# Movement layers in slots of the third Chebyshev product, and the first order's update inside the cell messages

## The chip, the cores and the metric

The kernel runs on one core of a Trainium2 chip. The metric is the device time of one execution in microseconds (us). The time before is the median of 3 runs, 23649.29 us (23648.51 to 23660.73).

## The reference

A graph of 12500 nodes with 32 features and 200000 edges goes through two residual layers. The first is two Chebyshev convolutions of order 2 and a graph attention. The second is a spline convolution, whose edge coordinates are first moved by a small network on the nodes (stn1 to stn4).

```python
prop = lambda h: norm * segment_sum((h * norm)[src], dst)
X1 = -re_norm * prop(X0) + X0 * (re_norm - 1.0)
X2 = -2.0 * re_norm * prop(X1) + X1 * 2.0 * (re_norm - 1.0) - X0
h = relu(concat([X0, X1, X2]) @ W.T + b)          # twice, so four products

h = elu(spline_conv(ones, row, col, basis, idx, stn1_w, stn1_b))
h = elu(spline_conv(h, row, col, basis, idx, stn2_w, stn2_b))   # sum over edges / degree + b
h = elu(h @ stn3_w + stn3_b)
t = h @ stn4_w + stn4_b                                          # three numbers per node
new_pseudo = clip(pseudo + t[col] - t[row], 0, 1)
```

The spline coordinates do not depend on the Chebyshev layers. What takes stn2's sums to `t` (scale by the degree, bias, elu, stn3, elu, stn4) is called the movement layers here. Their result is first used in the attention.

## The kernel before

Node tensors lie in SBUF as 125 partitions by 100 tiles (LO, NT). Edges, sorted and padded, stand in groups of 8 chunks of 128 (GRP), 208 groups. The program is a sequence of phases; each is a block of one instruction stream per engine, and ends with a barrier of all engines (class Phase). Nothing of one phase overlaps the next. Inside a phase the order on each engine is as written, and engines wait for each other on semaphores.

The phases around the change, in order:

- `cell_messages` (L2077), named msg1, computes the messages of stn2. SP loads groups of 8 chunks into four buffers (L2117), VectorE scales them (`scale`, L2186 to L2197), TensorE transposes and multiplies (L2133, L2148), VectorE weighs the products (`weigh`, L2214 to L2230), and POOL scatters the rows to `msgs1` by indirect DMAs (L2254), 8 a group, from two buffers. All loops are loops of the machine (Fori); VectorE's body is four groups.
- `chebyshev` cheb01c (L996): the first order's update of X1 from the product's sums, which an earlier phase made; three instructions of VectorE on 125x3200.
- `store_scaled` cheb02s (L973): X1 times norm to the DRAM tensor `table`, by two DMAs of SP.
- `propagate` cheb02p (L838) with `messages`: the second product, and beside it the sums of stn2 into h2 and h2b.
- `movement` (L2581): `scale_bias_elu` elu2 (L1112), `node_linear` stn3 (L1015), elu3, `node_linear` stn4 into t4. A node_linear goes over 25 blocks of four tiles: VectorE copies (L1037), TensorE transposes (L1087), ScalarE copies (L1069), TensorE multiplies (L1095), VectorE adds the bias and stores (L1045, L1047).
- cheb02c, node_linear cheb0l, store_scaled cheb11s.
- `propagate` cheb11p without messages: the third product. Then cheb11c, cheb12s, the fourth product cheb12p, and so on to the attention.

In a product, for group n = 2t + b with buffer b: ScalarE copies the group's indices as soon as the buffer's last gather has landed (L870); POOL waits for that and for the product before the last, and issues 8 indirect gathers of 128 rows from `table` (L887); VectorE compares edge targets with a row of numbers to make one-hots (`hot`, L905) and, behind the product, adds 8 tiles from PSUM to the accumulator (`add`, L911, by add_tiles at L1149); TensorE multiplies (L950). VectorE's body is one pair of groups: hot, hot, add, add. These are machine loops too:

```python
                with dve.Fori(1, groups // 2) as t:
                    for b in range(2):
                        hot(t, b, False)
                    add(t, 0)
                    add(t, 1)
```

Of the kernel before, what the change touches and what calls it, by code (L numbers as in the profile page):

```python
# [7 lines left out]
ALU = mybir.AluOpType  # L8
# [829 lines left out]
def propagate(nc, g, name, rec, tmap, table, accs, messages=None):  # L838
# [5 lines left out]
    with Phase(nc, name) as ph:  # L844
# [8 lines left out]
        src = SourceSums(nc, g, ph, *messages) if messages else None  # L853
        with nc.Block() as block:
# [10 lines left out]
            def _(act):  # L865
# [8 lines left out]
                with act.Fori(1, groups // 2) as t:  # L874
                    stage(t, False)
# [20 lines left out]
            def _(dve):  # L896
# [29 lines left out]
                with dve.Fori(1, groups // 2) as t:  # L926
# [8 lines left out]
                    add(t, 1)  # L935
                src_add(groups - 1, 1)
# [5 lines left out]
            def _(pe):  # L942
# [14 lines left out]
                with pe.Fori(1, groups // 2) as t:  # L957
                    product(t, False)
# [14 lines left out]
def store_scaled(nc, g, name, h, scale, table):  # L973

    shape = [LO, NT, h.shape[2]]
    with Phase(nc, name) as ph:
        out = ph.sb("out", shape)
        made, stored = ph.sem("made"), ph.sem("stored")
        with nc.Block() as block:
# [8 lines left out]
            def _(sp):  # L988
# [4 lines left out]
                sp.wait_ge(stored, 32)  # L993

# [1082 lines left out]
def cell_messages(nc, g, name, table, cmap, w, F, FO, msgs):  # L2077
# [14 lines left out]
    with Phase(nc, name) as ph:  # L2092
# [16 lines left out]
        sent = [ph.pool_dma_sem(f"sent{b}") for b in range(2)]  # L2109
        with nc.Block() as block:  # L2110
            @block.sync
            def _(sp):
# [67 lines left out]
            def _(dve):  # L2180
# [61 lines left out]
                with dve.Fori(1, groups // DEEP) as t:  # L2242
# [178 lines left out]
def program(nc, x_in, src, dst, edge_attr, lam, cheb_W, cheb_b, gat_Wsrc, gat_bsrc, gat_Wdst, gat_bdst, gat_attn,  # L2421
            gat_bias, stn1_w, stn1_b, stn2_w, stn2_b, stn3_w, stn3_b, stn4_w, stn4_b, conv_w, conv_b, out):
    whole = ExitStack()
    with whole:
# [150 lines left out]
        with ExitStack() as c2:  # L2575
# [3 lines left out]
            cell_messages(nc, g, "msg1", cells1, cmap, w2[:, :, :].rearrange("i k o -> i (k o)"), HID, HID, msgs1)  # L2579

        def movement(nodes):  # L2581

            scale_bias_elu(nc, g, "elu2", nodes, HID, g.rdeg[:, :], b2[:, :])
            node_linear(nc, g, "stn3", nodes, HID, w3[:, :], b3[:, :], HID, nodes)
            scale_bias_elu(nc, g, "elu3", nodes, HID, None, None)
            node_linear(nc, g, "stn4", nodes, HID, w4[:, :], b4[:, :], 3, t4[:, :, 0:3])

        att2 = rec[:, :, ATT:ATT + 3]
        with ExitStack() as c1:
            for layer in range(2):  # L2590
                for order in (1, 2):
                    name = f"cheb{layer}{order}"
                    if layer or order == 2:
                        store_scaled(nc, g, name + "s", cat[:, :, (order - 1) * D:order * D], g.norm[:, :], table)
                    if layer == 0 and order == 2:

                        with ExitStack() as c3:
                            h2 = sb("h2", [LO, NT, HID], F32, c3)
                            with ExitStack() as c4:
                                h2b = sb("h2b", [LO, NT, HID], F32, c4)  # L2600
                                propagate(nc, g, name + "p", rec, tmd, table,
                                          [acc[:, :, :], cat[:, :, 2 * D:3 * D]],
                                          (slo, tms, msgs1, HID, [h2[:, :, :], h2b[:, :, :]]))
                            movement(h2[:, :, :])
                    elif layer:
                        propagate(nc, g, name + "p", rec, tmd, table, [acc[:, :, :]])
                    chebyshev(nc, g, name + "c", acc[:, :, :], cat, order)
                node_linear(nc, g, f"cheb{layer}l", cat[:, :, :], 3 * D, cheb_w[:, :], b_cheb[:, :], D,
# [77 lines left out]
```

## Time and profile before

| | |
|---|---|
| median of 3 runs | 23649.29 us |
| the profiled execution | 23667.1 us |
| its span, first to last instruction | 23665.3 us |
| busy: PE, DVE, ACT, POOL | 54%, 57%, 9%, 72% |
| mean granted TensorE clock | 0.563 |

PE is TensorE, DVE VectorE, ACT ScalarE, POOL GpSimd, SP SyncE. Times in the trace are counted from the span's start. Busy shares are averages over some thirty phases with different limits. An instruction's idle time before it is given in brackets, with what ended it; `issue` is idle time in which the engine waited for nothing that the profile shows.

### The profile page before, as it was taken

What the parts mean: (1) busy time and instruction counts of PE and PEld (TensorE: products, weight loads), DVE (VectorE), ACT (ScalarE), POOL (GpSimd) and SP (SyncE); (2) the same over time, 40 slices, a digit from 0 to 9 for tenths busy, and PEclk for the clock granted to TensorE, in tenths of its full rate; (3) what the DMA queues carried; (4) which work ended last, traced back from release to release, by engine and by line L of the source; (5) the groups of instructions that cost most, each with busy time, mean ns of one, the idle gap of its engine ahead of it and who ended that gap; (6) DMA issues with size and microseconds to landing.
All of it is one profiled execution on the core that took longest, in us unless ns stands there. A gap on an engine that the chain in (4) does not pass through costs nothing. (4 is left out here: it accounts for less than half of the span.)

```text
span 23665.3 us, 278070 instructions
## 1 busy us (share of the span) xinstructions
PE 12777.5 (54%) x63839; PEld 11466.1 (48%) x63840; DVE 13599.1 (57%) x34964; ACT 2155.3 (9%) x5199; POOL 17026.7 (72%) x16546
## 2 busy tenths in 40 slices
PE   2222666677655555666633333334655699983332
PEld 2222666677654444666533323334654697442222
DVE  8886777677766665444422222223666654238887
ACT  0000111111110000000000000000212122210000
POOL 5776777577767777777377767775777677747777
PEclk7665666555567776555555555555556555555555
DMA  5001100011111111111100020002111212667777
GB/s 182 3 3 63 57 14 14 14 41 41 41 44 47 47 47 40 37 37 37 18 13 13 12 14 13 12 12 14 29 29 29 28 29 83 190 197 225 227 227 206
DMA packets 905954, 1436.39 MB, mean 61 GB/s; under 512 B 415170, under 2 KB 604057, under 8 KB 879758
## 3 DMA queue, kind: packets, MB, share of 16 engines
q0 software_dynamic: 608256, 803.77, 15.0%
q1 hardware_dynamic: 297511, 630.68, 8.7%
q14 instruction: 137, 1.12, 0.0%
q8 instruction: 50, 0.82, 0.0%
HBM read 854.70 MB, written 586.40 MB: 61 GB/s over the span
## 5 line engine op out<-in xcount | busy, mean ns | idle before, releaser
L1733 POOL DMA_INDIRECT sum_rows<-corners,cells x1664 | 1898.0, 1141 | 734.1 <-issue 460.0
L887 POOL DMA_INDIRECT cheb11p_rows<-table,cheb11p_at x1664 | 1657.4, 996 | 860.6 <-issue 491.4
L2254 POOL DMA_INDIRECT msgs<-msg_out,msg_at x1632 | 1806.2, 1107 | 591.5 <-issue 515.6
L1700 POOL DMA_INDIRECT cell_s<-hold x1664 | 1717.7, 1032 | 645.4 <-issue 550.3
L2069 POOL DMA_INDIRECT cells<-toc_pay,toc_at x1664 | 1639.4, 985 | 664.5 <-issue 522.4
L809 POOL DMA_INDIRECT rec_d<-wide,recs x1664 | 1722.8, 1035 | 546.7 <-issue 514.4
L887 POOL DMA_INDIRECT cheb02p_rows<-table,cheb02p_at x1664 | 1691.4, 1016 | 575.4 <-issue 502.4
L887 POOL DMA_INDIRECT cheb12p_rows<-table,cheb12p_at x1664 | 1657.8, 996 | 584.5 <-issue 493.2
L1251 POOL DMA_INDIRECT att_rows<-table_fst,att_at x1664 | 1630.7, 980 | 510.7 <-issue 507.0
L584 POOL DMA_INDIRECT rec_s<-scats_rec,scats_at x1568 | 1586.0, 1011 | 522.4 <-issue 494.4
L1810 PE MATMUL sum_sums<-acc 128*125 128x32 f32 x3328 | 737.2, 396 | 1715.9 <-issue 1185.8
L1810 PEld LDWEIGHTS sum_sums<-acc 128*125 128x125 f32 x3328 | 714.4, 329 | 1739.7 <-issue 1739.7
L950 PE MATMUL cheb12p_sums<-cheb12p_rows,cheb12p_oh 128*125 128x32 f32 x3328 | 738.5, 397 | 1503.7 <-issue 742.8
L950 PE MATMUL cheb11p_sums<-cheb11p_rows,cheb11p_oh 128*125 128x32 f32 x3328 | 738.5, 397 | 1490.8 <-issue 730.5
L950 PEld LDWEIGHTS cheb12p_sums<-cheb12p_rows,cheb12p_oh 128*125 128x125 f32 x3328 | 714.5, 329 | 1527.7 <-issue 1527.7
L950 PEld LDWEIGHTS cheb11p_sums<-cheb11p_rows,cheb11p_oh 128*125 128x125 f32 x3328 | 714.5, 329 | 1514.8 <-issue 1514.8
L1149 DVE TENSOR_TENSOR acc<-acc,cheb12p_sums 125x32 f32 x1664 | 311.1, 187 | 1597.9 <-PE cheb12p_sums L950 1381.3
L1149 DVE TENSOR_TENSOR acc<-acc,cheb11p_sums 125x32 f32 x1664 | 311.2, 187 | 1597.7 <-PE cheb11p_sums L950 1388.8
L2148 PE MATMUL msg_pp<-w,msg_hT 128*128 x3264 | 1067.7, 499 | 289.1 <-ACT msg_hT L2170 269.0
L950 PE MATMUL cheb02p_sums<-cheb02p_rows,cheb02p_oh 128*125 128x32 f32 x3328 | 738.5, 397 | 866.2 <-issue 398.5
L950 PEld LDWEIGHTS cheb02p_sums<-cheb02p_rows,cheb02p_oh 128*125 128x125 f32 x3328 | 714.5, 329 | 901.4 <-issue 820.6
L2148 PEld LDWEIGHTS msg_pp<-w,msg_hT 128*128 128x128 f32 x3264 | 825.1, 260 | 514.0 <-issue 352.1
(441 smaller groups left out, 33294.6 us busy)
## 6 DMA issues: line engine op xcount, KB each, us to landing
corners<-wide SPq DMA_DIRECT2D x200, 1050.0 KB
cells<-fill_fill SPq DMA_DIRECT2D x96, 578.0 KB
msg_pay<-cells SPq DMA_DIRECT2D x204, 272.0 KB, 2.8
msgs<-fill_fill SPq DMA_DIRECT2D x208, 256.0 KB
cheb02p_msg_rows<-msgs SPq DMA_DIRECT2D x208, 256.0 KB, 2.7
rec_d<-fill_fill SPq DMA_DIRECT2D x104, 304.0 KB
toc_raw<-rec_d SPq DMA_DIRECT2D x104, 304.0 KB
fse<-att_rows SPq DMA_DIRECT2D x208, 144.0 KB, 1.8
```

Source lines behind the costliest of these rows:

```text
L584: pool.indirect_dma_start(table[:, :], bass.IndirectOffsetOnAxis(ap=at[b][:, c:c + 1], axis=0), rec[b][:, c, :], None, bounds_check=P * NC ...
L809: pool.indirect_dma_start(table[:, :], bass.IndirectOffsetOnAxis(ap=rec[:, j, SROWD:SROWD + 1].bitcast(I32), axis=0), pay[b][:, c, :], Non ...
L887: pool.indirect_dma_start(rows[b][:, c, :], None, table[:, :], bass.IndirectOffsetOnAxis(ap=at[b][:, c:c + 1], axis=0)).then_inc(got[b], 16)
L950: last = nc.tensor.matmul(sums[b][:, c, :], oh[b][:, c, :], rows[b][:, c, :], start=True, stop=True)
L1149: done = nc.vector.tensor_tensor(to, to, sums[c], op)
L1251: pool.indirect_dma_start(rows[b][:, c, :], None, table[:, :], bass.IndirectOffsetOnAxis(ap=at[b][:, c:c + 1], axis=0)).then_inc(got[b], 16)
L1700: pool.indirect_dma_start(table[:, :], bass.IndirectOffsetOnAxis(ap=rows(j), axis=0), cells(j), None, bounds_check=P * NC - 1, oob_is_err= ...
L1733: pool.indirect_dma_start(rows[b][:, c, 0:W], None, corners[:, :], bass.IndirectOffsetOnAxis(ap=cells[:, j, 0:1].bitcast(I32), axis=0)).th ...
L1810: last = nc.tensor.matmul(sums[b % 2][:, c, :], oh[b % 2][:, c, :], msg[b % 2][:, c, :], start=True, stop=True)
L2069: pool.indirect_dma_start(cells[:, :], bass.IndirectOffsetOnAxis(ap=at[b][:, c:c + 1], axis=0), pay[b][:, c, :], None, bounds_check=P * NC ...
L2148: last = nc.tensor.matmul(to, hT[b][:, c, :], win, start=True, stop=True)
L2254: pool.indirect_dma_start(msgs[:, :], bass.IndirectOffsetOnAxis(ap=at[b][:, c:c + 1], axis=0), out[b][:, c, :], None, bounds_check=P * NC - 1,
```

## The change

1. The phases cheb01c and cheb02s are gone. Their four instructions of VectorE stand in `cell_messages` after the half of its groups (`next_order` and a multiply by norm into acc), between two loops; SP's loop of loads is split likewise, and between its halves SP waits for the result and stores it to `table`.
2. The phases elu2, stn3, elu3 and stn4 are gone. A new class `Movement` does their work in the third product, in blocks of four tiles. There are 29 slots, one behind every sixth group. In slot s, block s gets scale, bias and the start of its elu, block s-1 the end of it and its transposes, block s-2 the bias of stn3, block s-3 the end of the second elu, and block s-4 the bias of stn4. ScalarE's and TensorE's other parts of a slot come one pair later. For this the loops of VectorE, ScalarE and TensorE in the third product are written out (103 pairs); POOL's loop stays.
3. h2 lives on until the end of the third product. The work on the numbers is the same, apart from its cut into blocks.

```diff
 def propagate(..., messages=None, movement=None):
+        move = Movement(nc, g, ph, *movement) if movement else None
+        slot_at = {4 + 6 * s: s for s in range(Movement.SLOTS)} if movement else {}
 ...
             def _(act):
                 stage(0, True)
-                with act.Fori(1, groups // 2) as t:
-                    stage(t, False)
+                if move:
+                    for t in range(1, groups // 2):
+                        stage(t, False)
+                        if 2 * t - 2 in slot_at:
+                            move.scalar(act, slot_at[2 * t - 2])
 ...
             def _(dve):
+                if move:
+                    for t in range(1, groups // 2):
+                        pair(t)
+                        if 2 * t in slot_at:
+                            move.vector(dve, slot_at[2 * t])
 ...
             def _(pe):
+                if move:
+                    for t in range(1, groups // 2):
+                        product(t, False)
+                        if 2 * t in slot_at:
+                            move.turn(pe, slot_at[2 * t])
+                        if 2 * t - 2 in slot_at:
+                            move.product(pe, slot_at[2 * t - 2])
 ...
+class Movement:
+    T = 4
+    SLOTS = NT // 4 + 4
 ...
+    def vector(self, dve, s):
+        if self.real(s - 4):
+            m = s - 4
+            dve.wait_ge(self.made[1], m + 1)
+            nc.vector.tensor_tensor(self.to[...], self.py[1][:, :, :], bc(self.b4, ...), ALU.add
+                                    ).then_inc(self.taken[1], 1)
+        for k, back in ((1, 3), (0, 1)):
+            if k == 0 and self.real(s - 2):
+                m = s - 2
+                dve.wait_ge(self.made[0], m + 1)
+                nc.vector.tensor_tensor(y, self.py[0][:, :, :], bc(self.b3, 1, shape), ALU.add)...
+                nc.vector.tensor_scalar(self.low[1][:, :, :], y, 0.0, None, ALU.min)...
+            if self.real(s - back):
+                m = s - back
+                dve.wait_ge(self.exped[k], m + 1)
+                steps(nc.vector.tensor_scalar(low, low, 1.0, None, ALU.subtract))
+                nc.vector.scalar_tensor_tensor(out=y, in0=y, scalar=0.0, in1=low, op0=ALU.max,
+                                               op1=ALU.add).then_inc(self.x_ready[k], 1)
+        if self.real(s):
+            steps(nc.vector.tensor_tensor(y, y, bc(self.g.rdeg[...], 2, shape), ALU.mult))
+            steps(nc.vector.tensor_tensor(y, y, bc(self.b2, 1, shape), ALU.add))
+            nc.vector.tensor_scalar(self.low[0][:, :, :], y, 0.0, None, ALU.min)...
+
+    def scalar(self, act, s):
+        for k, back, keep in ((1, 2, 3), (0, 0, 1)):
+            if self.real(s - back):
+                act.wait_ge(self.low_ready[k], s - back + 1)
+                self.nc.scalar.activation(low, low, ACT.Exp).then_inc(self.exped[k], 1)
+            if self.real(s - keep):
+                act.wait_ge(self.turned[k], m + 1)
+                self.nc.scalar.copy(self.xt[k][:, :, :], self.pt[k][:, :, :]).then_inc(self.kept[k], 1)
+
+    def turn(self, pe, s):
+        for k, back in ((1, 3), (0, 1)):
+            if self.real(s - back):
+                pe.wait_ge(self.x_ready[k], m + 1)
+                ... four transposes into self.pt[k]
+
+    def product(self, pe, s):
+        for k, back in ((1, 3), (0, 1)):
+            if self.real(s - back):
+                pe.wait_ge(self.kept[k], m + 1)
+                ... four products into self.py[k]

 def cell_messages(..., msgs, acc, cat, nodes):
+        half_way = groups // DEEP // 2
             def _(sp):
-                with sp.Fori(1, groups // DEEP) as t:
+                with sp.Fori(1, half_way + 1) as t:
                     for b in range(DEEP):
                         load(t, b)
+                sp.wait_ge(scaled_x, 1)
+                to = nodes.rearrange("(p c) f -> p c f", p=LO)
+                for lo, hi in NODE_PARTS:
+                    sp.dma_start(to[lo:hi, :, :], acc[lo:hi, :, :]).then_inc(stored_x, 16)
+                with sp.Fori(half_way + 1, groups // DEEP) as t:
+                    for b in range(DEEP):
+                        load(t, b)
+                sp.wait_ge(stored_x, 32)
 ...
             def _(dve):
-                with dve.Fori(1, groups // DEEP) as t:
+                with dve.Fori(1, half_way) as t:
+                    for b in range(DEEP):
+                        group(t, b)
+                next_order(nc, g, Steps(dve, steps_x), acc, cat, 1)
+                nc.vector.tensor_tensor(acc, cat[:, :, D:2 * D], bc(g.norm[:, :], 2, [LO, NT, D]), ALU.mult
+                                        ).then_inc(scaled_x, 1)
+                with dve.Fori(half_way, groups // DEEP) as t:
                     for b in range(DEEP):
                         group(t, b)
```

Three places show how the order of instructions changes. The first is VectorE in the third product. Before, this is the end of the loop's body: the last of the eight adds (L1149), register work (ISA, REGISTER_ALU) and the branch.

```order
L54 REGISTER_ALU
L1149 ISA
L1149 TENSOR_TENSOR acc<-acc,cheb11p_sums 125x32
L54 REGISTER_ALU
L1149 ISA
L1149 TENSOR_TENSOR acc<-acc,cheb11p_sums 125x32
L54 REGISTER_ALU
L926 REGISTER_ALU
L926 COMPARE_AND_BRANCH
```

In the changed kernel, where a slot stands, the adds (now L1280) are followed by the block's ten instructions and these by the next pair's one-hots (L913; `mv_low` is the buffer of the elu, `mv_py` the products of stn3 and stn4 in PSUM, t is t4).

```order
L1280 TENSOR_TENSOR acc<-acc,cheb11p_sums 125x32
L1018 TENSOR_TENSOR t<-cheb11p_mv_py,b 125x4x3
L1033 TENSOR_SCALAR cheb11p_mv_low<-cheb11p_mv_low 125x256
L1034 SCALAR_TENSOR_TENSOR h<-h,cheb11p_mv_low 125x256
L1025 TENSOR_TENSOR h<-cheb11p_mv_py,b 125x256
L1028 TENSOR_SCALAR cheb11p_mv_low<-h 125x256
L1033 TENSOR_SCALAR cheb11p_mv_low<-cheb11p_mv_low 125x256
L1034 SCALAR_TENSOR_TENSOR h<-h,cheb11p_mv_low 125x256
L1039 TENSOR_TENSOR h<-h,rdeg 125x256
L1040 TENSOR_TENSOR h<-h,b 125x256
L1041 TENSOR_SCALAR cheb11p_mv_low<-h 125x256
L913 TENSOR_TENSOR cheb11p_oh<-iota,hold 128x1000 x2
```

The branch and its register work are gone, and ten instructions stand between the adds and the one-hots in every third pair; in the other pairs the one-hots follow the adds at once.

The second place is SP from the end of the loads in the cell messages on. Before, the table's store (`cheb02s_out`) is in a phase of its own.

```order
L2117 ISA
L2117 DMA msg_pay<-cells 128x544
L2122 REGISTER_ALU
L2122 COMPARE_AND_BRANCH
L2110 UNCONDITIONAL_BRANCH
L987 UNCONDITIONAL_BRANCH
L992 DMA table<-cheb02s_out 112x3200
L992 DMA table<-cheb02s_out 13x3200
```

Now it stands between two loops of loads, and reads acc.

```order
L2250 ISA
L2250 DMA msg_pay<-cells 128x544
L2255 REGISTER_ALU
L2255 COMPARE_AND_BRANCH
L2261 DMA table<-acc 112x3200
L2261 DMA table<-acc 13x3200
L2262 UNCONDITIONAL_BRANCH
L2262 ISA
L2250 ISA
L2250 DMA msg_pay<-cells 128x544
```

The store moved ahead of half of the loads, and waits for VectorE there.

The third place is VectorE in the middle of the cell messages: the end of one group's `weigh`, the four instructions that moved here, and the `scale` of the next group.

```order
L2370 COPY msg_at<-msg_pay 128x8
L2371 TENSOR_TENSOR msg_out<-msg_out,msg_o 128x512
L2383 REGISTER_ALU
L2383 COMPARE_AND_BRANCH
L1119 TENSOR_TENSOR acc<-acc,norm 125x3200
L1120 TENSOR_SCALAR acc<-acc,re 125x3200
L1121 SCALAR_TENSOR_TENSOR wide<-wide,re,acc 125x100x32
L2387 TENSOR_TENSOR acc<-wide,norm 125x3200
L2389 UNCONDITIONAL_BRANCH
L2389 ISA
L2327 TENSOR_SCALAR msg_rest<-msg_pay 128x24
```

Before, these four stood in the two phases behind the cell messages, and `scale` followed the branch.

## Rows read from the trace of the kernel before

**Rows 1.** Groups of instructions by line, 11836 to 14053 us: busy us, mean ns | idle us before.

```profile
L887 POOL DMA_INDIRECT cheb11p_rows<-table,cheb11p_at x1664 | 1657.4, 996 | 860.6 <-issue 491.4 <-ACT cheb11p_at L870 321.7 <-PE cheb11p_sums L950 47.5
...
L905 DVE TENSOR_TENSOR cheb11p_oh<-iota,hold 128x1000 f32<-128x1000 f32 x208 | 241.5, 1201 | 66.1 <-DVE acc L1149 66.1
```

**Rows 2.** One tile's instructions: duration ns min/median/max, first and last start us.

```profile
L887 POOL DMA_INDIRECT cheb11p_rows<-table,cheb11p_at x1664: 942/944/1980, 11837.5 to 14037.1; - x185
```

**Rows 3.** Timeline of VectorE (start us, us) from the second product's end to chebyshev.

```profile
11547.30 3.49 DVE L1164 TENSOR_TENSOR acc<-acc,wide 125x3200 f32<-125x3200 f32 x1
11551.97 6.83 DVE L1123 TENSOR_TENSOR h<-h,rdeg 125x6400 f32<-125x6400 f32 x1 [1.18 <-PEq L71]
...
11749.54 3.49 DVE L1007 TENSOR_TENSOR acc<-acc,norm 125x3200 f32<-125x3200 f32 x1 [0.94 <-PEq L71]
```

**Rows 4.** Timeline between the cell messages and the second product.

```profile
9260.67 3.49 DVE L1007 TENSOR_TENSOR acc<-acc,norm 125x3200 f32<-125x3200 f32 x1 [24.98 <-PEq L71]
9264.19 1.89 DVE L1008 TENSOR_SCALAR acc<-acc,re 125x3200 f32<-125x3200 f32 x1
9266.12 3.55 DVE L1009 SCALAR_TENSOR_TENSOR wide<-wide,re,acc 125x3200 f32<-125x3200 f32 x1
9270.87 3.49 DVE L985 TENSOR_TENSOR cheb02s_out<-wide,norm 125x3200 f32<-125x3200 f32 x1 [1.20 <-PEq L71]
...
9282.04 0.84 SPq L2283 DMA_DIRECT2D cheb02p_msg_rows<-msgs  x2
```

**Rows 5.** Timeline inside the third product (merged by engine, [idle before <-releaser]).

```profile
11984.31 3.54 PE L950 MATMUL cheb11p_sums<-cheb11p_rows,cheb11p_oh 128*125 128x32 f32 x16 [7.35 <-issue]
...
11988.72 2.49 DVE L1149 TENSOR_TENSOR acc<-acc,cheb11p_sums 125x32 f32 x8 [8.38 <-PE cheb11p_sums L950]
...
11989.78 0.94 POOL L887 DMA_INDIRECT cheb11p_rows<-table,cheb11p_at  x1 [0.30 <-issue]
...
11991.86 2.31 DVE L905 TENSOR_TENSOR cheb11p_oh<-iota,hold 128x1000 f32<-128x1000 f32 x2 [0.64 <-DVE acc L1149]
11992.28 1.60 POOL L887 DMA_INDIRECT cheb11p_rows<-table,cheb11p_at  x1 [0.30 <-issue]
...
11995.43 0.94 POOL L887 DMA_INDIRECT cheb11p_rows<-table,cheb11p_at  x1 [0.30 <-issue]
...
11996.60 3.56 PE L950 MATMUL cheb11p_sums<-cheb11p_rows,cheb11p_oh 128*125 128x32 f32 x16 [8.75 <-DMA cheb11p_rows<-table,cheb11p_at]
```

**Rows 6.** Timeline inside the cell messages.

```profile
8073.09 0.18 DVE L2186 TENSOR_SCALAR msg_rest<-msg_pay 128x24 f32<-128x24 f32 x1 [0.16 <-DVE msg_out L2230]
...
8073.82 1.23 DVE L2197 TENSOR_TENSOR msg_hs<-msg_pay,msg_fac 128x1024 f32<-128x1024 f32 x1
8074.09 1.80 POOL L2254 DMA_INDIRECT msgs<-msg_out,msg_at  x1 [0.30 <-issue]
...
8080.19 0.98 POOL L2254 DMA_INDIRECT msgs<-msg_out,msg_at  x1 [0.30 <-issue]
...
8082.37 0.69 DVE L2223 TENSOR_TENSOR msg_out<-msg_v,msg_rest 128x512 f32<-128x512 f32 x1 [3.34 <-DMA msgs<-msg_out,msg_at]
...
8085.12 0.20 DVE L2186 TENSOR_SCALAR msg_rest<-msg_pay 128x24 f32<-128x24 f32 x1 [0.66 <-DVE msg_out L2230]
```

**Rows 7.** Groups by line and shape, 11540 to 11760 us: the movement layers.

```profile
L1087 PE MATMUL stn_pt<-ident,stn_xs 125*64 125x125 f32 x200 | 51.6, 415 | 71.5 <-DVE stn_xs L1037 71.5
L1095 PE MATMUL stn_py<-w,stn_xt 64*125 64x64 f32 x200 | 48.2, 419 | 0.0
L1095 PE MATMUL stn_py<-w,stn_xt 64*125 64x3 f32 x200 | 45.8, 350 | 0.0
L1069 ACT COPY stn_xt<-stn_pt 64x500 f32<-64x500 f32 x50 | 28.4, 568 | 128.3 <-PE stn_pt L1087 128.3
...
L1045 DVE TENSOR_TENSOR stn_ys<-stn_py,b 125x256 f32<-125x256 f32 x25 | 10.6, 425 | 32.2 <-PE stn_py L1095 32.2
...
L1047 DVE TENSOR_SCALAR h<-stn_ys 125x256 f32 x22 | 6.5, 294 | 3.4 <-DVE stn_ys L1045 3.4
```

More of the change, by code:

```diff
@@ L835, in _, with propagate @@
                 sp.wait_ge(loaded, 16 * len(pairs))
-def propagate(nc, g, name, rec, tmap, table, accs, messages=None):
+def propagate(nc, g, name, rec, tmap, table, accs, messages=None, movement=None):
     groups = NC // GRP
@@ L873, in _ @@
                 stage(0, True)
-                with act.Fori(1, groups // 2) as t:
-                    stage(t, False)
+                if move:
[3 more added lines that the diff above has]
+                            move.scalar(act, slot_at[2 * t - 2])
+                else:
+                    with act.Fori(1, groups // 2) as t:
+                        stage(t, False)
             @block.gpsimd
@@ L925, in _, with pair @@
                 add(0, 1)
-                with dve.Fori(1, groups // 2) as t:
+                def pair(t):
                     for b in range(2):
@@ L935, in _ @@
                     add(t, 1)
+                if move:
[3 more added lines that the diff above has]
+                            move.vector(dve, slot_at[2 * t])
+                else:
+                    with dve.Fori(1, groups // 2) as t:
+                        pair(t)
                 src_add(groups - 1, 1)
@@ L956, in _ @@
                 product(0, True)
-                with pe.Fori(1, groups // 2) as t:
-                    product(t, False)
+                if move:
[5 more added lines that the diff above has]
+                            move.product(pe, slot_at[2 * t - 2])
+                else:
+                    with pe.Fori(1, groups // 2) as t:
+                        product(t, False)
@@ L993, in _, with next_order @@
                 sp.wait_ge(stored, 32)
+def next_order(nc, g, steps, acc, cat, order):
+    wide = [LO, NT, D]
+    a, b = (1, 2) if order == 1 else (3, 4)
+    before, to = cat[:, :, (order - 1) * D:order * D], cat[:, :, order * D:(order + 1) * D]
+    steps(nc.vector.tensor_tensor(acc, acc, bc(g.norm[:, :], 2, wide), ALU.mult))
+    steps(nc.vector.tensor_scalar(acc, acc, g.re[:, a:a + 1], None, ALU.mult))
+    steps(nc.vector.scalar_tensor_tensor(out=to, in0=before, scalar=g.re[:, b:b + 1], in1=acc,
+                                         op0=ALU.mult, op1=ALU.add))
+    if order == 2:
+        steps(nc.vector.tensor_tensor(to, to, cat[:, :, 0:D], ALU.subtract))
 def chebyshev(nc, g, name, acc, cat, order):
@@ L2578, in program @@
                        [(cat[:, :, 0:D], h0.rearrange("(p c) f -> p c f", p=LO))])
[L2579 to L2586, printed above, removed]
+            cell_messages(nc, g, "msg1", cells1, cmap, w2[:, :, :].rearrange("i k o -> i (k o)"), HID, HID, msgs1,
+                          acc[:, :, :], cat, table)
@@ L2588, in program @@
         att2 = rec[:, :, ATT:ATT + 3]
         with ExitStack() as c1:
[L2590 to L2608, printed above, removed]
-                            cat[:, :, 0:D] if layer == 0 else acc[:, :, :], relu=True)
@@ L2610, in program @@
+            chebyshev(nc, g, "cheb11c", acc[:, :, :], cat, 1)
+            store_scaled(nc, g, "cheb12s", cat[:, :, D:2 * D], g.norm[:, :], table)
+            propagate(nc, g, "cheb12p", rec, tmd, table, [acc[:, :, :]])
+            chebyshev(nc, g, "cheb12c", acc[:, :, :], cat, 2)
+            node_linear(nc, g, "cheb1l", cat[:, :, :], 3 * D, cheb_w[:, :], b_cheb[:, :], D, acc[:, :, :], relu=True)
             fdt = sb("fdt", [LO, NT, D + 4], F32, c1)
```

61 lines of the change are left out of this document (60 added, 1 removed).

## The prediction

> **What bounds the kernel now.** I read the groups of instructions by line first, for the stage that the change enters. In the third Chebyshev product the GpSimd engine (POOL) issues 1664 indirect gathers, one per 128 edges [rows 1]; half of them take at most 0.944 us [rows 2], and ahead of nearly each stands 0.30 us of issue: 1664 x (0.944 + 0.30) = 2070 us of the stage's 2200 (first gather 11837.5, last 14037.1 [rows 2]). It waits for TensorE for 47.5 us in all [rows 1]. So POOL sets this stage's end, and the other engines follow it. The reader is to see in rows 1 that the mean gather takes 0.996 us: 0.052 us x 1664 = 86.5 us, or 0.83 us per pair of groups (104 pairs), is lost to something.
>
> The timeline shows to what. A gather that starts at 11992.28, inside the first one-hot compare of the Vector engine (11991.86, 1.20 us long by rows 1), takes 1.60 us; the one at 11989.78, beside the eight adds that read PSUM, takes 0.94 [rows 5]. In the cell messages the scatter at 8074.09, inside a compare-sized multiply of two SBUF operands (8073.82, 1.23 us), takes 1.80 instead of the 0.98 of the one at 8080.19 [rows 6]. In both the excess is what was left of the Vector instruction less 0.12 to 0.14 us (0.78 left, 0.66 lost; 0.96 left, 0.82 lost). I call this a **hold**, and price it so: rest of the Vector instruction minus 0.13 us.
>
> Then the timelines between the stages: there POOL stands still and every microsecond counts.
>
> **The change, part by part.**
>
> *Movement layers leave the gap.* The second product ends with the join at 11547.30 + 3.49 = 11550.79; the movement's first instruction starts at 11551.97, and chebyshev's only at 11749.54 [rows 3]. Nothing else of use runs in between. After the change chebyshev follows the same barrier, so it starts at about 11551.97: **-197.6 us**.
>
> *First update and table store leave the gap.* The update starts at 9260.67 and the second product's first transfer is issued at 9282.04 [rows 4]. That product would start where the update did: **-21.4 us**.
>
> *The same work inside the cell messages.* The Vector engine gets four large instructions in one run: 3.49 + 1.89 + 3.55 + 3.49 = 12.4 us [rows 4]. Its lateness alone would be almost covered: it begins the next group at 8073.09, with the last one's results written, while POOL begins that group only at 8080.19 [rows 6], so it is 7.1 us ahead, and in a later group it waits 3.34 us for POOL's transfers (8082.37) [rows 6]. 12.4 - 7.1 - 3.3 leaves some 2 us. But three or four of these instructions read two SBUF operands or stream one at double rate, and each holds POOL: after a release POOL finishes (0.98 - 0.13), pauses 0.30 and starts again 1.15 us into the next one. The first holds it for 3.49 - 0.64 - 0.13 = 2.7 us (it meets it halfway through a 1.28 us period), the third and fourth for about 2.9 and 2.3: together **+8 us**, and while POOL is held the lateness does not show. Below: 2 us (no hold). Above: 12.4 us (POOL stopped throughout). I take 8, since the row at 8074.09 is such an instruction. The store of the table goes out on SP's queue between two loads that run four groups ahead of use, and the scatter of POOL doesn't pass SP: nothing, and if that cover were gone, one load (some microseconds).
>
> *The slots in the third product.* Per block of four tiles the Vector engine gets four instructions with two SBUF operands and one add from PSUM, all 125x256 and taken at 0.425 us, and four one-operand ones at 0.294 [rows 7]: 5 x 0.425 + 4 x 0.294 = 3.3 us, with a small add and the waits between them about 4. TensorE gets, over all 25 blocks, 51.6 + 48.2 + 45.8 = 146 us, ScalarE 28.4 us of copies [rows 7] and as many short Exp. All three wait far longer than that in this stage, and POOL gets nothing. What could reach POOL is the order: the block stands between the adds, which end at 11988.72 + 2.49 = 11991.21, and the one-hots that the next product needs. With 4 us they start at 11995.3 and the first is ready at 11996.5; the product starts anyway only at 11996.60, when its rows have landed [rows 5]. The transposes sit in TensorE's free stretch, 11984.31 + 3.54 = 11987.85 to 11996.60. If the cover were gone there is more: the product would end at 12000.2, and POOL needs its buffer at 11995.43 + 8 x 1.245 = 12005.4, so 5.2 us later. ScalarE's index copy of the next group is behind its two Exp and two copies of 0.57 us [rows 7], some 2 us, against the same limit. So **0** for waits.
>
> The blocks do hold POOL: four two-operand instructions of 0.425 us; a POOL start (one each 1.245 us) falls into the first 0.295 of one with chance 0.24 and loses 0.15 on average: 0.035 x 4 x 25 = **+4 us**. Below nothing; above, three POOL starts in each block lose the full 0.295: 22 us.
>
> *The loops written out.* The Vector loop of this product becomes straight code. In the cell messages the first instruction after a loop's branch starts 0.66 us after the last one, and 0.16 without a branch [rows 6]; the one-hots wait 0.64 after the adds [rows 5]. Written out, they come 0.5 us earlier against POOL's starts. In rows 5 POOL's start would then lie 0.92 us into the compare and lose 0.15 instead of 0.66. Not each pair gains: some starts then meet the second compare, right behind. Shifting the one-hots of all 103 loop pairs by 0.5 us against the recorded POOL starts and pricing each hold as above gives 0.50 us per pair instead of 0.83 (the unshifted ones give 0.86); behind a block they fall anywhere, which gives about the same. 0.33 x 103 = **-34 us**. This is the least sure term: at best all 86 us go; at worst each pair meets a compare right at its start, 1.20 - 0.13 = 1.07 us, +25 us.
>
> *Sum:* -197.6 - 21.4 + 8 + 4 - 34 = **-241 us**. The profiled execution took 23667.1 us (span 23665.3) and would take 23426; the median of the runs shown, 23649.29, is 17.8 us below it (0.08%), so the forecast is **23408 us**, -1.0%.
>
> **A rule weighed.** The hold is the term that decides between -241 and less. By rows 5 and 6 a compare or multiply of two SBUF operands holds POOL's indirect DMA. The Trainium skill (SBUF — State Buffer, Who interferes with whom) states that such a Vector instruction contends only with a GpSimd instruction that reads SBUF, and infers that descriptor generation isn't stalled by a tensor_tensor. By that the sum would be -219 + 2 = -217. The trace disagrees: 1.60 and 1.80 us where 0.94 and 0.98 are usual.
>
> **Rivals.**
> - *The holds don't shrink.* The one-hots meet POOL as badly as now, and the blocks hold it more (10 us): -219 + 8 + 10 = -201, 23448 us. For it: the loss hangs on a few tenths of a microsecond. Chance 0.20.
> - *POOL's long instructions have another cause* that goes with its own loop, and Vector work costs it nothing: -219 + 2 = -217, 23432 us. Against it: rows 5 and 6. This is where the skill's inference would lead. Chance 0.05.
> - *Blocks not covered.* Vector, TensorE and ScalarE wait for each other in a slot. Up to 4.1 + 5.2 = 9.3 us a block stays hidden; at 12 us POOL loses 2.7 x 25 = 68: 23476 us. Against it: in the code each wait but one looks back a whole slot (six groups, 63 us). Chance 0.06.
> - *Slower: straight code arrives late.* Three engines now run this stage from code that is never repeated. If one of them stood still for code in each pair, 5.2 us would be hidden, and from 5.2 + 241 / 103 = 7.5 us on the kernel is slower; at 9.5 us it is 4.3 x 103 = 443 - 241 = +202, 23851 us. Against it: the largest idle time that hangs on the flow of code in the rows is 0.5 us. The Trainium skill (Runtime: NRT & Kernel Launch, Instruction fetch mechanics) states that sequential code is fetched ahead and that it is taken branches that can stall; no run here shows it for these engines. Chance 0.03.
>
> **Chances and range.** Forecast 0.64, rivals as above, and 0.02 that it ends within 0.2% (47 us, about what a measurement of this kernel can tell from no change) because something that I don't see takes its place. Faster by over 0.2%: 0.64 + 0.20 + 0.05 + 0.06 = 0.95; same 0.02; slower 0.03. The bounds of the unknown terms give -219 - 86 + 2 = -303 (23346) and -219 + 12.4 + 22 + 25 = -160 (23490); this takes in the first three rivals and leaves out under 1 in 10.
>
> **What would show it.** In the changed profile: chebyshev's first multiply about 1.2 us behind the second product's join; the second product's first load where the update stood; one group of scatters in the middle of the cell messages some 8 us longer; in the third product a mean gather near 0.978 us instead of 0.996, POOL's waits for TensorE still near 50 us, and one-hots 0.15 us behind the adds. Wrong would be: POOL waiting for TensorE or ScalarE every sixth group, a mean gather above 1.0 us, or idle time for code on any engine of several microseconds.

## The result, and the profile after

The changed kernel takes 23402.81 us (median of 5 runs, 23398.99 to 23421.59) where the kernel before takes 23648.51 (23643.09 to 23660.73): ratio 0.9896, 95% interval 0.9885 to 0.9907, -246 us. The forecast was 23408. The profiled execution has a span of 23419.8 us, 245.5 less than before.

Where it went, in us. A stage runs from its first indirect DMA of POOL to the end of its last; a gap is what lies between two of them.

| | before | after | difference | predicted |
|---|---|---|---|---|
| cell messages | 2322.7 | 2333.6 | +10.9 | +8 |
| gap ahead of the second product | 29.9 | 9.3 | -20.6 | -21.4 |
| second product | 2236.9 | 2225.0 | -11.9 | 0 |
| gap ahead of the third product | 317.4 | 120.1 | -197.4 | -197.6 |
| third product | 2200.6 | 2169.0 | -31.6 | -34 + 4 |
| fourth product | 2200.8 | 2205.3 | +4.5 | 0 |
| all the rest | | | +0.6 | 0 |

**The gaps.** The timeline of the changed kernel, from the second product's join to chebyshev (start us, us, and in brackets the idle time before):

```profile
11521.04 3.49 DVE L1295 TENSOR_TENSOR acc<-acc,wide 125x3200 f32<-125x3200 f32 x1
11525.70 3.49 DVE L1138 TENSOR_TENSOR acc<-acc,norm 125x3200 f32<-125x3200 f32 x1 [1.17 <-PEq L71]
```

Chebyshev stands 1.17 us behind the join, where the movement layers stood [rows 3]. And from the end of the cell messages on:

```profile
9258.34 0.98 POOL L2401 DMA_INDIRECT msgs<-msg_out,msg_at  x1 [0.30 <-issue]
9267.49 0.82 SPq L2430 DMA_DIRECT2D cheb02p_msg_rows<-msgs  x2
...
9268.58 1.00 POOL L895 DMA_INDIRECT cheb02p_rows<-table,cheb02p_at  x1 [9.26 <-ACT cheb02p_at L872]
```

The second product's first load follows where the update stood [rows 4].

**The third product**, by line (busy us, mean ns of one, idle us before them), then POOL's gathers as a tile (ns min/median/max):

```profile
L895 POOL DMA_INDIRECT cheb11p_rows<-table,cheb11p_at x1664 | 1626.9, 978 | 662.2 <-issue 482.6 <-ACT cheb11p_at L872 128.0 <-PE cheb11p_sums L967 51.6
...
L913 DVE TENSOR_TENSOR cheb11p_oh<-iota,hold 128x1000 f32<-128x1000 f32 x208 | 240.2, 1196 | 11.3 <-DVE acc L1280 0.5
```
```profile
L895 POOL DMA_INDIRECT cheb11p_rows<-table,cheb11p_at x1664: 943/947/1975, 11613.7 to 13781.7; - x185
```

The mean gather fell from 996 [rows 1] to 978 ns, though the median rose by 3 ns (944 [rows 2] to 947), and POOL still waits some 50 us for TensorE. So it is the holds that shrank. Summed over the gathers, what one-hots cost went from 84 to 47 us, and the slots' own instructions added 3.4; the 3 ns on 1664 gathers took 5 us back. A slot in the timeline:

```profile
12741.71 2.50 DVE L1280 TENSOR_TENSOR acc<-acc,cheb11p_sums 125x32 f32 x8 [8.29 <-PE cheb11p_sums L967]
12744.35 0.17 DVE L1018 TENSOR_TENSOR t<-cheb11p_mv_py,b 125x12 f32<-125x12 f32 x1
...
12747.66 0.29 DVE L1041 TENSOR_SCALAR cheb11p_mv_low<-h 125x256 f32<-125x256 f32 x1
12747.87 2.30 DVE L913 TENSOR_TENSOR cheb11p_oh<-iota,hold 128x1000 f32<-128x1000 f32 x2
12753.46 2.50 DVE L1280 TENSOR_TENSOR acc<-acc,cheb11p_sums 125x32 f32 x8 [3.29 <-PE cheb11p_sums L967]
```

The block takes 3.6 us; then the one-hots follow without a pause, and the adds behind them still wait 3.29 us for TensorE: the block is covered. In all 29 slots this wait is 3.28 us or more. Written-out code had been the slower rival. It shows as 25 pauses of at most 0.51 us between adds, 9.7 us in all (the loop had one of 0.34), hidden likewise.

**The cell messages**, VectorE's and POOL's rows around the four moved instructions:

```profile
8034.80 3.49 DVE L1119 TENSOR_TENSOR acc<-acc,norm 125x3200 f32<-125x3200 f32 x1 [0.31 <-DVE msg_out L2371]
8038.33 1.89 DVE L1120 TENSOR_SCALAR acc<-acc,re 125x3200 f32<-125x3200 f32 x1
8040.25 3.55 DVE L1121 SCALAR_TENSOR_TENSOR wide<-wide,re,acc 125x3200 f32<-125x3200 f32 x1
8043.83 3.49 DVE L2387 TENSOR_TENSOR acc<-wide,norm 125x3200 f32<-125x3200 f32 x1
```
```profile
8035.65 4.69 POOL L2401 DMA_INDIRECT msgs<-msg_out,msg_at  x1 [0.30 <-issue]
8040.64 4.01 POOL L2401 DMA_INDIRECT msgs<-msg_out,msg_at  x1 [0.30 <-issue]
8044.96 3.22 POOL L2401 DMA_INDIRECT msgs<-msg_out,msg_at  x1 [0.31 <-issue]
```

Three scatters take 4.69, 4.01 and 3.22 us instead of 0.98, 8.98 us more together; the other 2 us of the stage's +10.9 are spread over its other scatters. The second and third end 0.85 us after the Vector instruction in which they started, which is the hold as priced (0.98 - 0.13). The first doesn't fit: by the rule it would end at 8039.14. It ended at 8040.34, 0.12 us after the tensor_scalar.

### The profile page after: what moved, and what is told of

The parts are those of the page before. It is cut to its first block and busy times, and to the rows that moved or that the text cites. A ratio compares the mean times of both kernels' runs of the same rounds, so it can differ in the third digit from the quotient of the medians.

```text
span 23419.8 us, 274078 instructions
## 1 busy us (share of the span) xinstructions
PE 12756.7 (54%) x63839; PEld 11439.4 (49%) x63840; DVE 13591.6 (58%) x35056; ACT 2158.2 (9%) x5247; POOL 17000.7 (73%) x16546
## 5 line engine op out<-in xcount | busy, mean ns | idle before, releaser
L1280 DVE TENSOR_TENSOR acc<-acc,cheb12p_sums 125x32 f32 x1664 | 310.9, 187 | 1602.0 <-PE cheb12p_sums L967 1393.2
L1280 DVE TENSOR_TENSOR acc<-acc,cheb11p_sums 125x32 f32 x1664 | 311.0, 187 | 1528.2 <-PE cheb11p_sums L967 1279.4
```

The lines of the kernel that those rows point to most:

```text
L1280: done = nc.vector.tensor_tensor(to, to, sums[c], op)
```

## The experiments

Each is a small edit. Stage lengths are counted as in the table, in one profiled execution of each kernel; runs 2 and 5 to 10 were executed once. Two things vary by themselves: the median gather of a product is 944 or 945 ns in some profiles and 947 in others, worth up to 5 us on a product, and the attention's gathers, which no edit touches, take between 2137.6 and 2147.3 us over the twelve kernels.

**1. Only the Vector loop of the third product written out, in the kernel before.**

```diff
-                with dve.Fori(1, groups // 2) as t:
-                    ...
+                if written:
+                    for t in range(1, groups // 2):
+                        pair(t)
```

> The kernel before with one edit: in the third product only the Vector engine's loop of pairs is written out; nothing is moved, there are no slots, and TensorE's and ScalarE's loops stay. My theory (the one-hots come 0.5 us earlier and meet the starts of POOL's gathers better): the pause from the adds to the one-hots falls from 0.64 to 0.15 us, the mean gather from 0.996 to about 0.976 us, and the third product from 2200 to about 2166 us (by the shift of the recorded starts, 103 pairs x 0.33); the kernel is about 34 us faster than before, 0.15%. Rival (the long gathers have another cause, or the gain in the changed kernel came from the slots or from the other engines' code): gathers at 0.996 us and 2200 us, as before. If my theory holds, the changed kernel's 2169 less this stage is what the slots cost: about +4 us.

```profile
L887 POOL DMA_INDIRECT cheb11p_rows<-table,cheb11p_at x1664 | 1618.9, 973 | 860.6 <-issue 482.5 <-ACT cheb11p_at L870 321.8 <-PE cheb11p_sums L957 56.3
```

Third product 2161.7 us, -38.8; the mean gather 973 ns; the kernel 0.9978 of before (0.9969 to 0.9987, which holds the 0.16% that the stage gives). The written-out Vector loop alone gives the gain. What the change does in this product beyond that, the slots and the written-out loops of ScalarE and TensorE, costs 2169.0 - 2161.7 = 7.3 us; both profiles have a median gather of 947 ns. In four runs below whose third product is the same (runs 4 to 7) it takes 2164.9 to 2166.2, but with a median gather of 944 or 945 ns, so these are no smaller price.

**2. The one-hots late again, in the changed kernel.**

```diff
+                        else:
+                            for _ in range(5):
+                                late(nc.vector.memset(g.junk[:, :], 0.0))
```

> The changed kernel with five tiny memsets, one after the other, on the Vector engine between the adds and the next pair's one-hots, in the 74 pairs of the third product that have no slot behind them: the one-hots come some 0.45 us later again, while the code stays written out. My theory: the holds of these pairs go back to about 0.83 us, that is 0.33 x 74 = +24 us, third product 2169 to about 2193 us, mean gather about 0.992 us. Rival (the gain was in the written-out code itself, not in where the one-hots fall against POOL): no change, since 0.45 us of lateness is far below the 5.2 us that are hidden: 2169 us and 0.978 us.

```profile
L895 POOL DMA_INDIRECT cheb11p_rows<-table,cheb11p_at x1664 | 1652.8, 993 | 663.2 <-issue 490.1 <-ACT cheb11p_at L872 131.0 <-PE cheb11p_sums L972 42.0
```

The third product took 2195.6 us with a mean gather of 993 ns: what was gained went with the place of the one-hots. The pause came out as 0.77 us, longer than the 0.6 meant.

**3. The row of numbers in PSUM, in the changed kernel.**

```diff
+                Steps(dve, lit_made)(nc.vector.tensor_copy(lit[:, :], g.iota[:, :]))
...
-                    nc.vector.tensor_tensor(oh[b][:, :, :], bc(g.iota[:, 0:LO], 1, [P, GRP, LO]),
+                    nc.vector.tensor_tensor(oh[b][:, :, :], bc(lit[:, 0:LO], 1, [P, GRP, LO]),
```

> The changed kernel with one operand of the one-hot compares moved: the row of numbers is first copied to PSUM and read from there, in the second, third and fourth product; the same work otherwise. My theory (a Vector instruction holds POOL's gather only while it reads two SBUF operands): the holds by one-hots vanish in all three. In the changed kernel they are 47 us in the third product, 87 in the fourth and 103 in the second; so about -47 (2169 to 2122), -87 (2205 to 2118) and -100 (2225 to 2125), the mean gather near 0.947 us in each, the kernel about 230 us faster than the changed one, near 23170. Rival one (it is any long Vector instruction that holds POOL, wherever its operands lie): no change in any of them. Rival two, where the Trainium skill's inference would lead (SBUF - State Buffer, Who interferes with whom: descriptor generation is not stalled by a tensor_tensor): no change either, 23403. Between them: if TensorE's waits take the place of the holds, less than half of the 230.

```profile
L899 POOL DMA_INDIRECT cheb11p_rows<-table,cheb11p_at x1664 | 1580.4, 950 | 665.6 <-issue 484.2 <-ACT cheb11p_at L876 131.8 <-PE cheb11p_sums L972 49.6
L899 POOL DMA_INDIRECT cheb02p_rows<-table,cheb02p_at x1664 | 1577.2, 948 | 567.4 <-issue 509.5 <-ACT cheb02p_at L876 29.1 <-PE cheb02p_sums L972 28.8
L899 POOL DMA_INDIRECT cheb12p_rows<-table,cheb12p_at x1664 | 1577.0, 948 | 586.4 <-issue 481.4 <-PE cheb12p_sums L972 59.0 <-ACT cheb12p_at L876 46.0
```
```profile
L918 DVE TENSOR_TENSOR cheb11p_oh<-cheb11p_lit,hold 128x1000 f32<-128x1000 f32 x208 | 239.5, 1192 | 11.0
```

All three means fell to the unheld gather's 947 ns within 1 ns, but for 4.6 us in the third product, of which the slots make 3.4. The stages: 2225.0 to 2135.4, 2169.0 to 2123.7, 2205.3 to 2120.4, together -220 us. The kernel takes 23185.79 us (5 runs, 23180.55 to 23199.78), 0.9801 of before (0.9788 to 0.9815): it beats both kernels. The compare is as long as it was (1192 ns, 1196 in the changed kernel). Of the gathers of the three products 688 still start inside a compare with over 0.16 us of it left, and none of them is held. So it is the compare's second SBUF operand that holds POOL.

The Trainium skill (SBUF — State Buffer, Who interferes with whom) infers that a tensor_tensor doesn't stall descriptor generation; by that the gathers should not be held, and in every kernel here with both operands in SBUF they are. Its rule that two SBUF inputs contend with a GpSimd instruction that reads SBUF would agree, if a gather's reading of its indices counts as such; no run here shows which part of the gather is held.

**4. The first part undone, in the changed kernel.** The update and the store stand in their own phases again.

> The changed kernel with its first part undone: the first order's update and the store of the table stand in phases of their own again, ahead of the second product; the movement stays in the slots. My theory: the cell messages lose the 10.9 us that they had gained, the gap ahead of the second product gets back 20.6 us, so about +10 us against the changed kernel, near 23413. The second product had fallen by 11.9 us although none of its instructions changed, which I had not foreseen: if it is the first part that did it (its table is stored 1200 us earlier, its streams start in another relation), it goes back to about 2237 us and the kernel to about +22; if it is a matter of how the streams of one execution fall, it stays near 2225 or lies anywhere within 12 us of it.

23408.54 us (0.9896, 0.9881 to 0.9911, of before): +6 by the medians, inside the scatter. The stages are plainer: cell messages 2323.4, gap 30.4, so +21.1 - 10.2 = +11 for this part. The second product took 2221.9: the first part did not shorten it.

**5 to 7. One more Vector instruction after every fourth group of the cell messages**, 50 in all, in the changed kernel. Run 5 is shown; 6 has a memset and 7 a tensor_scalar in its place.

```diff
+                    Steps(dve, more_s, t - 1)(nc.vector.tensor_tensor(
+                        cat[:, :, 2 * D:3 * D], cat[:, :, 0:D], cat[:, :, 0:D], ALU.mult))
```

> The changed kernel with one extra multiply of two SBUF operands, 125x3200 (3.5 us like the first of the moved instructions), after every fourth group of the cell messages, 50 in all, into columns that nothing reads before they are cleared. My theory (hold: rest of the Vector instruction less 0.13 us): each holds the one scatter that starts in it; with starts 1.28 us apart that is 3.49 - 0.64 - 0.13 = 2.7 us on average, 50 x 2.7 = +136 us (+110 to +150 us) on the cell messages' 2334, and 3.5 us of lateness stays hidden. Rival one (lateness only): about 0, since POOL begins its group some 7 us behind the Vector engine and that waits 3.3 us for POOL in every second group. Rival two (POOL stops throughout): 50 x 3.5 = +175.

> The same place and count as the run with the extra multiplies, but a memset of 125x3200 (2.7 us, no operand read). My theory: it holds nothing and its lateness is hidden, so 0 to +10 us on the cell messages' 2334. Rival (any long Vector instruction holds POOL): 2.73 - 0.64 - 0.13 = 2.0 us x 50 = +98 us.

> The same place and count, but a tensor_scalar of 125x3200 with one SBUF operand, 1.9 us, like the second of the moved instructions. In the changed kernel the first scatter under the moved work ended 0.12 us after such an instruction, later than my rule gave. Theory one (an instruction at double rate holds the last 0.12 us of the indirect DMA that would end in it, until it is over itself): ends of POOL are 1.28 us apart, so each loses 1.89 - 0.64 = 1.25 us on average, 50 x 1.25 = +62 us on 2334. Theory two (only two-operand instructions hold, and that end was chance): 0 to +5 us. The Trainium skill (SBUF - State Buffer, Who interferes with whom) makes the double-rate forms the ones that POOL's descriptors wait for, which would be theory one.

One place of each, in this order:

```profile
7040.98 3.49 DVE L2386 TENSOR_TENSOR wide<-wide 125x3200 f32<-125x3200 f32 x1 [0.15 <-DVE msg_out L2371]
7041.98 3.34 POOL L2405 DMA_INDIRECT msgs<-msg_out,msg_at  x1 [0.30 <-issue]
```
```profile
7037.50 2.73 DVE L2386 MEMSET wide<- 125x3200 f32 x1 [0.85 <-DVE msg_out L2371]
7037.81 0.98 POOL L2403 DMA_INDIRECT msgs<-msg_out,msg_at  x1 [0.30 <-issue]
7039.09 0.98 POOL L2403 DMA_INDIRECT msgs<-msg_out,msg_at  x1 [0.30 <-issue]
```
```profile
7043.23 2.35 POOL L2405 DMA_INDIRECT msgs<-msg_out,msg_at  x1 [0.30 <-issue]
7043.63 1.83 DVE L2386 TENSOR_SCALAR wide<-wide 125x3200 f32<-125x3200 f32 x1 [0.16 <-DVE msg_out L2371]
```

The multiply holds the scatter that starts in it (1.00 us in: 3.49 - 1.00 - 0.13 = 2.36 us lost, x 50 = 118); the stage took 2449.3, +116. I had counted on starts anywhere in a period (136); here they fall at the same place each time.

The memset holds nothing: scatters that start and end in it take 0.98 us. The stage's +12 us, a little more than the 0 to 10 expected, lies with the groups' own multiplies, which now meet the scatters elsewhere and hold them some 15 us more.

The tensor_scalar catches a scatter that was already 0.40 us under way and lets it end 0.12 us after itself: 1.37 us lost, x 50 = 68; the stage took +88. The 20 us left over, which theory one did not have, are again with the groups' own multiplies: the holds by that of `scale` (L2338) grew from 125 to 146 us.

So there are two holds: an instruction with two SBUF operands delays an indirect DMA that starts in it, and the tensor_scalar one that would end in it. The second is what prolonged the first scatter above. The Trainium skill (SBUF — State Buffer, A bandwidth-pool intuition that's wrong (but worth ruling out)) has a transfer that waits for descriptors blocked until the Vector instruction's end plus some 115 ns; 0.12 us is what the rows show.

**8 and 9. The same code at another place.** 46 tiny memsets in an early phase where VectorE has nothing to do, first in the changed kernel, then in the kernel before.

```diff
+            @block.vector
+            def _(dve):
+                steps = Steps(dve, filled)
+                for _ in range(fill):
+                    steps(nc.vector.memset(g.junk[:, :], 0.0))
```

> The changed kernel with 46 tiny memsets on the Vector engine in an early phase in which it has nothing to do (the load of stn2's weights, ahead of the cell messages): no work is added to the second product, its Vector loop only stands further back in the engine's code, at instruction 2388 instead of 2339. What is to be explained: the second product took 2237 and 2234 us in two kernels with the old code and 2222 to 2225 in six with the new, though nothing in it changed. In the rows one pause of 0.1 us a turn moves: before, it lies ahead of the sixth add between the two one-hots of a turn (instruction 2278), in three new kernels ahead of what is instruction 2397 in each, though their loops begin at 2339, 2341 and 2343. Theory: the pause belongs to a place in the code; where it falls between the two one-hots, the second comes 0.11 us later after POOL's start and holds POOL the longer by that. Here instruction 2397 is the ninth of the loop and falls between the one-hots: the second one-hot starts near 0.90 us instead of 0.79 after POOL's start, and the second product goes back to about 2235 us (+11). Rival (the table, the tensors' places or the phases ahead made the second product shorter): it stays at 2222 to 2225.

> The same edit in the kernel before: the Vector loop of the second product begins at instruction 2309 instead of 2260. Theory (the pause belongs to a place in the code): instruction 2397 is now the 88th of the loop, among the last adds, and the pause leaves the stretch between the one-hots: the second product falls from 2235 to about 2223 us, the opposite sign of the other run from the same edit. Rival: it stays at 2234 to 2237.

The eight adds between the one-hots, in the changed kernel and in run 8 (the third to fifth of them and the second one-hot):

```profile
10347.06 0.22 DVE L1280 TENSOR_TENSOR h<-h,cheb02p_src_sums 125x64 f32 x1
10347.20 0.21 DVE L1280 TENSOR_TENSOR h2b<-h2b,cheb02p_src_sums 125x64 f32 x1
10347.56 0.22 DVE L1280 TENSOR_TENSOR h<-h,cheb02p_src_sums 125x64 f32 x1
...
10348.72 1.20 DVE L913 TENSOR_TENSOR cheb02p_oh<-iota,hold 128x1000 f32<-128x1000 f32 x1 [0.31 <-DVE h2b L1280]
```
```profile
10354.15 0.22 DVE L1286 TENSOR_TENSOR h<-h,cheb02p_src_sums 125x64 f32 x1
10354.38 0.22 DVE L1286 TENSOR_TENSOR h2b<-h2b,cheb02p_src_sums 125x64 f32 x1
10354.75 0.22 DVE L1286 TENSOR_TENSOR h<-h,cheb02p_src_sums 125x64 f32 x1
...
10355.91 1.20 DVE L919 TENSOR_TENSOR cheb02p_oh<-iota,hold 128x1000 f32<-128x1000 f32 x1 [0.31 <-DVE h2b L1286]
```

In run 8 the step to the fourth add is 0.23 us instead of 0.14, where the theory put it; the second one-hot starts 0.91 us after POOL's start instead of 0.79, its holds grow from 64 to 76 us, and the second product takes 2236.2, as the theory had it. Run 9 misses: 2237.2, no fall. The pause did leave the stretch between the one-hots, and the second one-hot came earlier (0.80 us, holds 75 to 67). But the loop's branch became shorter too, from 0.75 to 0.62 us, and with it other compares, those of the sums beside it, began to hold POOL (4 to 21 us), which cancels what the first and second one-hots gave (8 to 9 us each). That the pause belongs to a place in the code stands; that it alone sets the stage's time does not. What the place of a loop does to its branch was not tried apart.

These two runs also moved stages that I had not aimed at. In run 8 the fourth product took 2147.4 us instead of 2205.3, though none of its instructions changed (pause 0.755 us instead of 0.649). POOL's line in the changed kernel and in run 8:

```profile
L895 POOL DMA_INDIRECT cheb12p_rows<-table,cheb12p_at x1664 | 1662.7, 999 | 585.5 <-issue 488.0 <-PE cheb12p_sums L967 50.1 <-ACT cheb12p_at L872 47.4
```
```profile
L901 POOL DMA_INDIRECT cheb12p_rows<-table,cheb12p_at x1664 | 1604.5, 964 | 585.6 <-issue 480.1 <-PE cheb12p_sums L973 56.9 <-ACT cheb12p_at L878 48.6
```

In run 9 the third product, still a loop, took 2171.5 with a pause of 0.77: about what the change gave by writing it out. So "earlier is better" could not be the whole reason.

**10. Later on purpose**: seven memsets instead of the five of run 2.

> The changed kernel with seven tiny memsets between the adds and the one-hots in the 74 pairs of the third product without a slot (five of them, in an earlier run, made the pause 0.77 us and the holds 72 us). Here the pause becomes about 1.0 us, 0.85 us later than in the changed kernel. Theory (only where a one-hot falls against POOL's starts counts, and starts are 1.245 us apart): with the loop written out and no memsets most first one-hots start 0.55 us behind a POOL start; 0.85 us later they start 0.15 us behind the next one, the following start then falls 1.10 us into a compare of 1.20 us, and its rest is below the 0.13 us that cost nothing; the second one-hot, 1.12 us behind, is missed in the same way. So later is better here: one-hot holds of the 74 pairs fall from 0.45 to 0.1 to 0.3 us, the third product to 2145 to 2160 us. Rival (the earlier the one-hots, the shorter the holds, as my prediction's working reads): more holds than with five memsets, 2195 to 2205 us.

```profile
11703.22 2.50 DVE L1285 TENSOR_TENSOR acc<-acc,cheb11p_sums 125x32 f32 x8 [8.08 <-PE cheb11p_sums L972]
11705.90 0.81 DVE L954 MEMSET junk<- 128x1 f32 x7 [0.18 <-DVE acc L1285]
11706.74 2.31 DVE L913 TENSOR_TENSOR cheb11p_oh<-iota,hold 128x1000 f32<-128x1000 f32 x2
```

The pause is 1.02 us and the third product 2157.9, 11 us below the changed kernel's (5 of them by the shorter median gather) and 38 below run 2's. The stage came out as expected, the step behind it not quite: the first one-hots start some 0.32 us behind a POOL start instead of 0.15, and the holds of the pairs without a slot fell from 0.43 to 0.33 us, not to 0.1 to 0.3. One-hot holds in the third product by the pause: 0.15 us 42 to 47 us (run 1, the change), 0.64 us 84 (before), 0.77 us 55 and 72 (runs 9 and 2), 1.02 us 39. So it is not the length of the pause (0.77 us gave both 55 and 72), but where a compare falls between two starts of POOL 1.25 us apart. In the eleven kernels with the row of numbers in SBUF, each of the some 4200 gathers that started more than 0.05 us into a one-hot compare, with 0.15 us or more of it left, lost what was left of it less 0.11 to 0.13 us.

## Why the prediction was right, and where it was not

- **Movement out of the gap, update and store out of the gap**: -197.4 and -20.6 where -197.6 and -21.4 stood. Nothing that ran in these gaps was hidden, as rows 3 and 4 had it.
- **The same work inside the cell messages**: +10.9 instead of +8, inside its bounds; over five kernels with this work and four without (leaving out runs 5 to 7) the stage takes 2331.3 to 2333.6 against 2322.7 to 2323.5, so +8 to +11. The step that failed is the first hold: I priced it with its own instruction alone (2.7 us). The tensor_scalar behind it took it over and let it end only after itself, so it cost 3.7; that an instruction at double rate (the tensor_scalar takes 1.89 us where the multiply takes 3.49) holds POOL was said ahead of the sum, but its price was left out, and that it catches the end of a scatter was not seen. The other two holds cost 3.0 and 2.2 (2.9 and 2.3). Lateness stayed hidden, and the store cost nothing that shows.
- **Slots in the third product**: no waits; 3.4 us of holds by the slots' instructions (4). The difference to run 1 is 7.3 us: the one-hots cost 47 us where they cost 42 in run 1. Behind a block they cost 0.49 us a pair, in the other pairs 0.43, in run 1 0.39, so "about the same" was a little too hopeful.
- **Loops written out**: -39 alone (run 1) instead of -34. This miss and the slots' cancel, so that the stage's -31.6 beside -30 is in part luck. The size came from shifting the one-hots against the recorded starts, and that held. The words around it did not: I gave the earlier one-hot as the reason, and runs 9 and 10 get the same or more from a later one. So -34 holds against the place where the loop happened to stand: in run 9 the same loop, not written out, took 29 us less.
- **The rule weighed**: the hold is real and goes with the second SBUF operand (runs 3, 5, 6). The rival in which POOL's long gathers have another cause fell with run 3, that in which holds don't shrink with runs 1 and 2, that of blocks not covered with the 3.28 us or more of wait left behind each slot, that of straight code arriving late with pauses of at most 0.51 us.
- **Not in the sum**: the second product's -11.9 and the fourth's +4.5, in stages whose instructions nobody touched. The fourth's is the median gather (944 to 947 ns, 5 us). The second's is its one-hots, whose holds fell from 114 to 99 us. Seven kernels with the changed code had a second product of 2222 to 2225, two with the old one 2234 and 2237; run 8 shows that the place of its loop in the code is enough for the difference. Without these two the total would have been -238, so the forecast was not spoilt by them. But nothing in its working could have told, and that the two left the total within 5 us of the forecast is luck.

## What to carry to other kernels

Where POOL's indirect DMAs set a stage's time, count what the other engine does while they start: a compare of 1.20 us with both operands in SBUF made single gathers up to 1.04 us longer, and one operand moved to PSUM gave 217 us here, nearly as much as the whole change. Work with one SBUF operand is not always free either: the tensor_scalar here held POOL, while the compare with one operand in PSUM, and a memset, did not. And read a gain of some tens of microseconds in such a stage with care: the same instructions at another place of the code were worth as much.

## What the runs showed of the hardware that was not expected

- The same loop, moved in the engine's code by instructions far ahead of it, gets another pause at its branch (0.62 to 0.86 us in the fourth product over the runs; with 0.755, 0.786 and 0.859, in runs 8, 2 and 10, it took 2147.4, 2191.1 and 2154.7 us, otherwise 2200.8 to 2206.3) and a pause of 0.1 us at another of its instructions. The fourth product took 2147 to 2206 us with nothing changed in it, 2.7% of the stage and 0.25% of the kernel; with the compare's operand in PSUM it took 2120.
- The relation between two engines repeats from turn to turn: each of the 50 extra multiplies began 0.4 us after a start of POOL. A mean over all phases mis-sizes such a term (136 us worked out, 116 measured).
- An indirect DMA that would end under a tensor_scalar ends 0.12 us after it, also where it had started before: one began 0.40 us ahead of it (alike at all 50 places of run 7), another had begun under the instruction before.
